# Sixteen buffers instead of eight for the experts' tiles, and two tenants of the memory regions exchanged

## The diff under test

`TB` becomes 16, so `hs` and `y_sb` hold eight pairs. Both move from the first shared memory region to the second, where the payload rows `pay` lie before, and `y_tok` moves the other way, to a tenancy of the first region that it shares with `o_sb` and that follows the net's intermediates. The last waits on the scatters are counted for each buffer by itself, as 72 tiles aren't a multiple of 16.

```diff
--- before.py
+++ after.py
@@ -51,7 +51,7 @@
 ROW = D + 2
 ID, WT = D, D + 1
 Y_ROWS = B * L * TOP + 2 * E * P
-TB = 8
+TB = 16
 LOADS = 24
 MASKED = -3.0e38
 EPS = 1e-5
@@ -211,20 +211,19 @@
         last = (UNITS - 1) % BUFS
         r1 = region([t for k in ((last + 1) % BUFS, (last + 2) % BUFS, last)
                      for t in ((f"q{k}", [P, L], F32R), (f"k{k}", [P, 2, L], F32R))],
-                    [("hs", [P, TB, ROW], F32), ("y_sb", [P, TB, D], F32),
-                     ("h_hi", [P, 2, 2, P], F32R), ("h_lo", [P, 2, 2, P], F32R), ("s_f", [P, 2, 2, I], F32),
+                    [("h_hi", [P, 2, 2, P], F32R), ("h_lo", [P, 2, 2, P], F32R), ("s_f", [P, 2, 2, I], F32),
                      ("g_f", [P, 2, 2, I], F32), ("gt_hi", [P, 2, CH], F32R), ("gt_lo", [P, 2, CH], F32R),
-                     ("full_tiles", [1, E, B * NB], F32), ("passed", [1, TILES, E], F32), ("left_out", [1, TILES, E], F32),
-                     ("o_sb", [P, 2, CB, D], F32)])
+                     ("full_tiles", [1, E, B * NB], F32), ("passed", [1, TILES, E], F32), ("left_out", [1, TILES, E], F32)],
+                    [("y_tok", [P, NCH, CB, TOP, D], F32), ("o_sb", [P, 2, CB, D], F32)])
         q_s = [r1[f"q{k}"] for k in range(BUFS)]
-        hs, y_sb, h_hi, h_lo, s_f, g_f, gt_hi, gt_lo = (
-            r1[n] for n in ("hs", "y_sb", "h_hi", "h_lo", "s_f", "g_f", "gt_hi", "gt_lo"))
-        full_tiles, passed, left_out, o_sb = (r1[n] for n in ("full_tiles", "passed", "left_out", "o_sb"))
+        h_hi, h_lo, s_f, g_f, gt_hi, gt_lo = (
+            r1[n] for n in ("h_hi", "h_lo", "s_f", "g_f", "gt_hi", "gt_lo"))
+        full_tiles, passed, left_out, y_tok, o_sb = (r1[n] for n in ("full_tiles", "passed", "left_out", "y_tok", "o_sb"))
         r2 = region([("probs", [P, BUFS, G, CH], F32), ("v_unit", [P, BUFS, NB, G, 32], F32)],
                     [("pay", [P, B, TOP, NB, ROW], F32)],
-                    [("y_tok", [P, NCH, CB, TOP, D], F32)],
+                    [("hs", [P, TB, ROW], F32), ("y_sb", [P, TB, D], F32)],
                     [(f"qk_{part}1", [P, 2, 2, CH], F32R) for part in ("hi", "lo")])
-        probs, v_unit, pay, y_tok = (r2[n] for n in ("probs", "v_unit", "pay", "y_tok"))
+        probs, v_unit, pay, hs, y_sb = (r2[n] for n in ("probs", "v_unit", "pay", "hs", "y_sb"))
         r3 = region(
             [("rope_sb", [P, 2, L], F32), ("w_proj", [P, 5, D], F32), ("wmod_sb", [P, 6 * D], F32), ("mask_f", [P, 2, 2, P], F32), ("sums_f", [P, 2, P], F32),
              ("xn", [P, 2, CB, D], F32), ("h_t", [P, 2, CH], F32), ("rot1", [P, 2, CH], F32),
@@ -417,7 +416,7 @@
                     sp.wait_ge(S["sent"], 16 * B * TOP * NB)
                 load_tile(t, at[t % LOADS])
             for k in range(TB):
-                sp.wait_ge(y_sent[k], 16 * (TILES // TB))
+                sp.wait_ge(y_sent[k], 16 * ((TILES - 1 - k) // TB + 1))
             y_v = y_dram[0:B * L * TOP, :].rearrange("(i a p k) d -> i p a k d", a=CB, p=P, k=TOP)
             for i in range(NCH):
                 sp.dma_start(y_tok[:, i], y_v[i]).then_inc(y_loaded[i], 16)
```

## What the kernel has to compute

```python
x = x + ga * attention(layernorm(x) * (1 + ca) + sa)
h = layernorm(x) * (1 + cb) + sb
probs = softmax(h @ wg.T)
topk_w, topk_idx = top_k(probs, 2);  topk_w /= sum(topk_w)
h1 = einsum('th,eih->tei', h, w1)          # 128 -> 256, for each expert
h3 = einsum('th,eih->tei', h, w3)
y = einsum('tei,ehi->teh', silu(h1) * h3, w2)
out = x + gb * einsum('te,teh->th', expert_w, y)
```

## Baseline

| what | value |
|---|---|
| median of three runs | 1105.38 us |
| profiled execution, own time | 1109.98 us |
| its span | 1108.2 us |
| granted TensorE clock, mean of the span | 0.785 |
| TensorE busy | 720.6 us (65%) |
| VectorE busy | 582.8 us (53%) |
| ScalarE busy | 477.4 us (43%) |
| GpSimd busy | 309.0 us (28%) |
| TensorE's share of the chain that ended last | 50% |
| DMA's share of that chain | 14% |

### One profiled run, no edit

One profiled execution on the slowest core, in us unless ns is written; L12 is line 12 of the kernel. 1 busy time (PEld: TensorE's weight loads), 2 busy tenths in 40 slices (PEclk: granted clock), 3 DMA queues, 4 the chain that ended last, 5 costly groups with the idle time before them and its releaser, 6 DMA issues.

```text
span 1108.2 us, 14538 instructions
## 1 busy us (share of the span) xinstructions
PE 720.6 (65%) x5050; PEld 413.9 (37%) x5050; DVE 582.8 (53%) x1010; ACT 477.4 (43%) x960; POOL 309.0 (28%) x378
## 2 busy tenths in 40 slices
PE   6977999999999999999874003533533543443540
PEld 4533443444434444443474003433433433433440
DVE  6896888888888888885277102211121121121125
ACT  5805776777767777777572002111111111111120
POOL 5921223232322222221047760121121111111130
PEclk9966999999999999998976556666666666666665
DMA  5775111111111111100001211000000000000006
GB/s 181 251 265 202 32 32 32 32 32 32 32 27 34 30 29 35 34 6 2 1 4 49 73 51 29 19 22 26 20 21 27 19 20 28 20 19 29 21 28 227
DMA packets 43003, 57.49 MB, mean 52 GB/s; under 512 B 7458, under 2 KB 30372, under 8 KB 42532
## 3 DMA queue, kind: packets, MB, share of 16 engines
q1 hardware_dynamic: 36544, 44.67, 13.8%
q0 software_dynamic: 4352, 8.99, 2.2%
q10 hardware_dynamic: 2036, 2.90, 0.7%
HBM read 31.83 MB, written 25.25 MB: 52 GB/s over the span
## 4 chain that ended last, share of the span: by engine, by line
PE 50%; DVE 14%; DMA 14%; ACT 8%; issue 8%; POOL 5%; SPq 1%; ACTq 0%; POOLq 0%; DVEq 0%
PE ps L1168 12%; PE ps L1190 11%; DMA y_rows<-y_sb,hs 7%; DVE neg L836 6%; PE ps L1132 6%; DMA hs<-slots 5%; ACT probs L639 4%; POOL slots L542 4%; PE ps L1328 3%; PE ps L1326 3%; PE ps L1327 3%; PE ps L1316 2%; PE ps L1349 2%; PE ps L1338 1%; DVE g_f L1020 1%
## 5 line engine op out<-in xcount | busy, mean ns | idle before, releaser
L836 DVE TENSOR_REDUCE neg<-ps 128x2 f32<-128x1024 f32 (+3 forms) x320 | 344.5, 1115 | 57.1 <-PE ps L1132 37.2
L639 ACT ACTIVATE probs<-ps 128x512 f32<-128x512 f32 (+2 forms) x640 | 321.5, 555 | 120.6 <-PE ps L1190 112.9
L1316 PE MATMUL ps<-identf,hs 128*128 128x128 f32 x72 | 23.5, 429 | 281.3 <-issue 195.2
L481 POOL TENSOR_SCALAR_AFFINE_SELECT probs<-probs 128x512 f32<-128x512 f32 x128 | 81.2, 634 | 363.2 <-ACT probs L639 363.2
L1168 PE MATMUL ps<-probs,v_unit 128*32 128x512 f32 (+3 forms) x1536 | 169.5, 515 | 0.2 <-POOL probs L481 0.2
L1190 PE MATMUL ps<-q,k 64*128 64x512 f32 (+3 forms) x768 | 156.9, 432 | 18.7 <-ACT probs L639 13.4
L549 POOL DMA_INDIRECT y_rows<-y_sb,hs x72 | 68.9, 957 | 347.3 <-DVE y_sb L1033 336.0
L1010 DVE TENSOR_TENSOR h_lo<-ps,h_hi 128x256 fp32r<-128x256 f32 x36 | 15.3, 425 | 284.2 <-ACT h_hi L720 284.2
L720 ACT ACTIVATE h_hi<-ps 128x256 fp32r<-128x256 f32 x36 | 13.8, 383 | 296.8 <-PE ps L1316 296.8
L1132 PE MATMUL ps<-k,q 64*128 64x512 f32 (+2 forms) x640 | 129.1, 435 | 11.3 <-DVE neg L836 7.4
L1190 PEld LDWEIGHTS ps<-q,k 64*128 64x128 f32 x768 | 70.5, 190 | 149.9 <-ACT probs L639 130.5
(11 more groups left out here) (159 smaller groups left out, 923.3 us busy)
## 6 DMA issues: line engine op xcount, KB each, us to landing
q<-q_split SPq DMA_DIRECT2D x64, 104.0 KB
k<-k_split SPq DMA_DIRECT2D x64, 96.0 KB
hs<-slots SPq DMA_DIRECT2D x72, 65.0 KB, 1.8
q_split<-qk_hi SPq DMA_DIRECT2D x16, 256.0 KB, 4.1
k_split<-qk_hi SPq DMA_DIRECT2D x16, 256.0 KB, 4.2
y_tok<-y_rows SPq DMA_DIRECT2D x8, 512.0 KB, 7.3
x_sb<-in_x SPq DMA_DIRECT2D x4, 512.0 KB, 4.3
q_split<-qk_lo SPq DMA_DIRECT2D x8, 256.0 KB, 4.1
```

Of the source, the lines that this page charges most:

```text
L481: nc.gpsimd.affine_select(out=tile, in_=tile, compare_op=ALU.is_ge, fill=0.0, base=0, pattern=[[0, G], [1, P]], channel_multiplier=-1).the ...
L639: nc.scalar.activation(probs[:, q % BUFS, heads[0]:heads[-1] + 1, off:], ps[:, at % SCORE_RING, 0:len(heads) * (CH - off)].rearrange("p (h ...
L836: nc.vector.tensor_reduce(dst, src, axis=X, op=ALU.max, negate=True).then_inc(S["emptied"], 1)
```

## Measured

New time over old: 0.7595, so faster.

The kernel takes 840.72 us (median of four runs, 837.79 to 841.33) instead of 1106.2 us (1103.45 to 1108.96); the ratio is 0.7595, 95% interval 0.7568 to 0.7621. The profiled execution took 841.33 us, its span 839.5 us.

A forecast was written before the change was run, and what follows sets the result against it. The ring of eight buffers was taken to bound the experts' loop: 371 us became 124 plus 20 for register loads and cold restarts, net 227, plus 9 for first wait and drain, 236 us saved; 870 us, range 852 to 922.

The forecast's parts named there:

- What set the pace before: Experts' loop of 36 pairs: the ring of eight buffers is the limit, no engine; scatters follow each other at 12.3 us.
- What the iteration would cost without the wait: Experts' loop: TensorE's 5.67 us of work at the low clock becomes about 3.4, 4.0 allowed with gaps; 31 iterations, 124 us.
- The clock: TensorE in the experts' loop: if its clock stays low, an iteration takes 5.7 to 6 us, the kernel 920 to 930.
- leave the path: Experts' loop, sixteen buffers: pair p+8 waits for pair p, so scatter and load have about five iterations of slack.
- SyncE's issue: Strongest way to slower: loads wait for the sync engine's issue, 12 us stay, 1,112 us; chance of slower 0.01.
- The reads of expert numbers: Two later loads of 24 expert numbers into TensorE's registers come onto the path; with cold restarts 20 us.
- The 31 iterations before: The experts' loop iterations that waited, from the turn at 691.43 us on, took 371 us together, 12.0 us each.
- the wait of the fifth pair, the first that waited, and a faster drain: First wait in the experts' loop and the drain: 9 us saved beyond the net 227 us.

## Afterwards

### Why the prediction missed its range, though it named the right cause

- **What set the pace before.** The prediction held that in the experts' loop the ring of eight buffers did, and no engine: each iteration (two tiles, a pair) ran scatter, load and TensorE's work in line. This was right. With only the memory regions exchanged and eight buffers kept, the kernel took 1106.8 us; with ten buffers 928.84, with twelve 864.25, with sixteen 840.72, with twenty 839.22. The main cause of the 265 us is that a tile's load no longer waits for the scatter of the pair whose work has only just ended: the ordinary iteration fell from 11.9 to 2.93 us. The Trainium skill, in "Perfetto Trace Analysis", section "Optimization Strategy", says that the same gap again and again on the engine that should be full can mean too little memory for the next tile, the number of buffers among its causes; the trace agrees, with 6.6 to 6.8 us of TensorE idle in each iteration from the fifth pair on.

- **What the iteration would cost without the wait.** This step failed, and it is nearly the whole miss. The prediction took 5.67 us of busy time at the low clock, scaled it by the duration of TensorE's turning of a pair's rows at either clock (0.38 against 0.66 us) to 3.4 us, and allowed 4.0 us with gaps. It is 2.93 us, without gaps: 31 x 1.07 = 33 us too much. The allowance for gaps is 31 x 0.6 = 18.6 us of them and the scaling 31 x 0.47 = 14.6 us. The allowance had no row under it: where TensorE isn't kept waiting the kernel after shows 20.53 of 20.53 us busy. In the scaling, the ratio of 0.58 gives 3.3 us and not 3.4, and the ratio itself is too high, as it comes from durations. The same product lasts, before and after:

```profile
763.83 0.63 PE L1327 MATMUL ps<-w_hi,h_lo 128*128 x1
...
683.97 0.40 PE L1326 MATMUL ps<-w_hi,h_lo 128*128 x1
```

In both, about 0.2 us of the duration overlaps the next product, so this part did not scale; starts that follow each other without a gap show the pace. The chain of waits lists TensorE's pieces one after the other, before:

```profile
763.60 0.43 PE ps L1326
764.03 0.43 PE ps L1327
764.45 0.43 PE ps L1328
```

and after:

```profile
683.90 0.23 PE ps L1325
684.13 0.24 PE ps L1326
684.37 0.23 PE ps L1327
```

A product of 512 columns costs 0.43 us there and 0.23 here. The ratio is 0.535, and with the gapless iteration at the low clock, 5.47 us in the kernel with ten buffers, it gives 5.47 x 0.535 = 2.93 us. The Trainium skill, in "TensorE: Matmul & The Clock Gate", section "Wait — 56ns, not 53.3ns?", puts 512 columns at 426.7 ns cold and 215.7 ns warm, start to start; the trace agrees on the first and has 230 ns for the second.

- **The clock.** The prediction expected it to rise once the waits were gone, and gave the low clock as the case for 920 to 930 us. It rose to 1.00, and in an ordinary iteration stays there. Its share was measured: with eight buffers and the idle time filled by products that nobody reads, the granted clock of an ordinary iteration was 1.00 (2.4 GHz, the higher of its two levels; the lower is 1.2 GHz) and the kernel took 1059.9 us, its ordinary iteration 10.15 us instead of 11.94. So of the 9.0 us saved in an iteration the clock gives 1.8 us with the wait still there, and the wait 7.2 us. Over 31 iterations that is 55 and 224 us; 22.5 us are lost again around the reads of registers, and the loop is 257 us shorter. The split depends on the order: with the wait gone and the clock still low an iteration takes 5.47 us (ten buffers, where nothing waited), so the wait taken first gives 6.5 us and the clock 2.5. Either way the wait is the larger part.

- **Scatter and load "leave the path".** The prediction gave them about five iterations of slack. They left it for 29 of 31 iterations; TensorE began pairs 12 and 24 late, by 2.7 and 1.2 us. The prediction overlooked that SyncE, before it loads the tiles of these pairs, reads the next 24 row addresses, for 7.7 us, and only after it has waited for a buffer to come free; it named SyncE's issue only as a way in which the 12 us would stay. Slack that is counted in iterations shrinks with them. An estimate: sixteen buffers let a lap take 5 x 2.93 = 14.7 us, the lap itself needs the 10.15 us measured with the idle time filled, and the 4.5 us between them are less than the read by 3.2 us. With twenty buffers it is 7 x 2.93 - 10.15 = 10.4 us, enough, and both pairs are on time there; yet the loop is only 1.8 us shorter than with sixteen. Why the second delay is the smaller one stays open.

- **The reads of expert numbers.** TensorE reads 24 expert numbers into its registers ahead of every twelfth pair. The two reads inside the loop were priced at 20 us with the cold restarts; together with the two late pairs they cost 22.5 us. With twenty buffers, where no late pair is mixed in, the two cost 111.6 - 31 x 2.93 = 20.7 us, the first of them (10.86 - 2.93) + (5.47 - 2.93) + (3.11 - 2.93) = 10.7 us. This term held.

- **The rest.** The 31 iterations before were put at 371 us and took 370.4. For the wait of the fifth pair, the first that waited, and a faster drain 9 us were forecast: that wait gave 6.9 us (10.24 to 3.35 us), the time from the start of the last pair to the kernel's end fell from 46.3 to 45.5 us, and a further 3.6 us of the profiled difference arose ahead of the loop, which the change doesn't touch, so that the sum comes near the 9 us is in part luck. The loop was forecast at 124 + 20 = 144 us and took 113.4: 33 us less on the iterations and 2.5 us more on the reads. This makes up the 29 us between 870 and 840.72.

### What to carry to other kernels

Where a loop's iterations are evenly spaced and an engine idles ahead of each, find the lap round the ring of buffers (scatter, load, and the work from there to the next scatter of the same buffer): its length divided by the iterations that fit into it, or one iteration's work, whichever is larger, is the pace. Here a lap of 12 us gave 12 us at one iteration (eight buffers) and 6.1 at two (ten); at three (twelve) the clock was mostly up, the lap shorter, and the mean 3.64; from five on (sixteen) it was the engine's own 2.93 us. Count a lap's slack in microseconds of the new, shorter iterations. Price the engine's own work by the starts of instructions that follow each other without a gap, at the clock that a busy engine will get, and add no allowance for gaps without a row that shows them. Then look for what hid in the wait: here the reads of 24 numbers into registers, which overlapped it before, cost about 10 us each after.

### What the runs showed of the hardware

- With eight buffers the iterations alternate between 11.5 and 12.3 us in nearly the whole loop, at granted clocks of 0.70 and 0.59 over 12 us. Idle times of 1.3 to 1.7 us ahead of each turn left the granted clock at 1.00 (the kernel with the filled wait); after 2.56 us of idle (at 706.76 us with sixteen buffers) the turning of a pair's rows took 0.66 us, as at the low clock. With ten buffers and 3.56 us of idle it still took 0.41 us at 699.02 us, and from 699.81 us on each product took 0.43 us.
- A read of 24 values into TensorE's registers shows as 4.5 to 8.2 us of idle with "issue" as its releaser (8.20 us for the first read of the loop, 7.8 us for the others with twenty buffers, 4.5 and 4.7 with ten), and SyncE's read of 24 row addresses took 7.7 us (695.01 to 702.73 us), with nothing in the rows of busy time to show it.
- GpSimd starts one scatter 1.26 us after the other, so a pair costs it 2 x 1.26 = 2.52 us. VectorE is busy for 14.64 / 7 = 2.09 us of an ordinary iteration and ScalarE for 12.23 / 7 = 1.75 us, so GpSimd stands nearest to TensorE's 2.93 us; whether it would be the next limit wasn't tried.
